# One block for token layers and MLP, early context keys and values, and new slot tables

## The diff under test

The MLP becomes a class whose four engine programs are called at the end of the engine programs of the token layers, inside the same block; its buffers take the memory of `q1`, `k1`, `v0`, `v1` and `masked` (and of `mask1` and `probsT`), its PSUM banks are those of the token layers. Layer 2 writes its keys and values into the upper halves of their tiles; layer 3 keeps context and own keys apart, each with a job of its own, so that what comes from the context waits for the context alone. Layer 0 gets eight warming matmuls, another place for the load of its weights, and a swapped order of two projections. All tables of slots are new; weighing with V is placed by a table in place of a fixed lag of 8 slots.

```diff
-L0_PLACED = [(-1, ("Mm", 0)), (-1, ("Mn", 0)), (2, ("Mm", 1)), (2, ("Mn", 1)), (3, ("V", 0)), (5, ("V", 1)), ...
+L0_PLACED = [(-1, ("Mn", 0)), (-1, ("Mm", 0)), (2, ("Mn", 1)), (2, ("Mm", 1)), (4, ("V", 0)), (5, ("V", 1)), ...
-L0_PACE = (3, 2)
+L0_PACE = (4, 1)
...
                 sp.dma_start(c_sb[:, b, :], a["ctx"][b]).then_inc(c_loaded[b], 16)
+                if b == 0:
+                    sp.dma_start(w_sb[:, :, :], a["l0_weights"]).then_inc(w_loaded, 16)
                 sp.dma_start(core.x[:, b, :], a["x"][b]).then_inc(x_loaded[b], 16)
...
-            act.dma_start(w_sb[:, :, :], a["l0_weights"]).then_inc(w_loaded, 16)
...
+            def spin(count):
+                for _ in range(count):
+                    pe.matmul(sc[0][:, 0:P], identity[:, :], identity[:, :], start=True, stop=True)
+            pe.wait_ge(made, 2)
+            spin(4)
             pe.wait_ge(w_loaded, 16)
             pe.wait_ge(core.cols_loaded, 16)
...
-            pe.wait_ge(made, 2)
+            spin(4)
...
-PLACED = [..., (3, 5, ("k", 4, 0)), (3, 5, ("k", 4, 2)), ..., (4, 9, ("k", 5, 0)), ..., (4, 13, ("k", 5, 1)), ...]
+PLACED = [..., (3, 4, ("k", 4, 3, 0)), (3, 4, ("k", 4, 3, 1)), ..., (4, 8, ("k", 5, 1, 0)), ..., (4, 13, ("k", 5, 0, 0)), ...]
-LO_PACE = [(1, 4), (3, 3), (3, 3), (4, 1), (4, 4), (3, 2)]
+LO_PACE = [(1, 3), (3, 2), (4, 3), (2, 3), (2, 3), (3, 4)]
+WEIGHED_AT = [9, 12, 17, 20, 25, 28, 32, 35, 40, 43, 48, 52, 56, 60, 65, 68, 73, 76, 80, 84]
...
-            return TURNED_BY_ACT[tile(t)[0]][t % 2]
+            return TURNED_BY_ACT[tile(t)[0]][t % TOGETHER]
...
-            first = s - WEIGH_LAG * TOGETHER
-            return [first] if first % TOGETHER == 0 and 0 <= first < TILES else []
+            return [n * TOGETHER for n, slot in enumerate(WEIGHED_AT) if slot == s]
...
-                return k_sb[e % 2][:, 0:DC * GP].rearrange("p (c b k) -> p c b k", c=DC, b=G)
-            return k_sb[e % 2][:, :].rearrange("p (c b k) -> p c b k", c=DC, b=G)
+                return k_sb[e % 2][:, DC * GP:].rearrange("p (c b k) -> p c b k", c=DC, b=G)
+            return k_sb[e % 2][:, :].rearrange("p (n c b k) -> p n c b k", n=2, c=DC, b=G)
...
+        def from_context(job):
+            return job[0] in "kv" and (job[3:] or (0,))[0] == 0
...
-                if kind == "q" or (layer == 3 and (kind == "k" or kind == "v" and job[3] == 1)):
+                if kind == "q" or kind in "kv" and not from_context(job):
                     jobs.wait_kept(pe, mm_kept, [("x", e, b) for b in range(G)])
...
-                    for n in range(2 if layer == 3 else 1):
-                        last = core.project(pe, to[:, n * GP:(n + 1) * GP], k_weight, slice(job[2] * P, (job[2] + 1) * P), (cT, xT)[n])
+                    last = core.project(pe, to[:, 0:GP], k_weight, slice(job[2] * P, (job[2] + 1) * P), cT if from_context(job) else xT)
...
+            mlp.sync(sp)        # at the end of each engine's program
...
+            pe.wait_ge(max_done, TILES)
+            jobs.wait_kept(pe, mm_kept, [("r", 5, b) for b in range(G)])
+            mlp.tensor(pe, down_free)
...
+            jobs.wait_kept(act, mm_kept, [("u", f) for f in range(mlp.EARLY)])
+            mlp.scalar(act)
...
+            mlp.vector(dve)
...
+            mlp.gpsimd(pool)
```

More of the change, by code:

```diff
@@ L41 @@
 TOGETHER = 4
-WEIGH_LAG = 2
 TURNED = 8
@@ L652 @@
[L652 to L660, removed]
+PLACED = [(0, 0, ("x", 1, 0)), (0, 1, ("v", 0, 1, 0)), (0, 1, ("v", 0, 0, 0)), (0, 1, ("x", 1, 1)), (0, 4, ("q", 1, 0)), (0, 7, ("v", 1, 1, 0)),
[16 rows of a table added]
@@ new lines @@
+SPLITS = [(0, 0, ("ctx", 1), ("v", 0, 0, 0)), (0, 6, ("k2", 0), None), (0, 8, ("k2", 1), None), (0, 12, ("v2", 0), ("k", 1, 0)),
[6 rows of a table added]
+LO_PACE = [(1, 3), (3, 2), (4, 3), (2, 3), (2, 3), (3, 4)]
+TURNED_BY_ACT = [[True, False, True, False], [True, False, False, True], [False, False, False, True], [True, False, False, False],
+                 [True, True, False, False], [True, False, True, True]]
+KEPT_BY_ACT = {("k", 2, 0), ("k", 2, 1), ("k", 2, 2), ("k", 3, 1), ("k", 3, 2), ("k", 3, 3), ("k", 4, 0, 0), ("k", 4, 0, 1), ("k", 4, 1, 0),
[3 rows of a table added]
@@ L663, in at, with __init__, sync, tensor @@
+WEIGHED_AT = [9, 12, 17, 20, 25, 28, 32, 35, 40, 43, 48, 52, 56, 60, 65, 68, 73, 76, 80, 84]
+HI_BY_ACT = {("ctx", 1), ("ctx", 4), ("ctx", 5), ("down0", 0), ("down0", 1), ("k2", 0), ("k2", 1), ("k3", 1), ("o2", 0), ("o2", 1), ("o3", 0),
+             ("q2", 0), ("q2", 1), ("q3", 0), ("up0", 0), ("up0", 1), ("up1", 0), ("up1", 1), ("v2", 1), ("v3", 1)}
+RESIDUAL_LEAD = 3
+NORMS = {2: ((0, 2), (0, 5), (0, 9)), 3: ((1, 1), (1, 2), (1, 4))}
 def at(session, slot):
     return FIRST[max(0, session)] + slot if session >= 0 else -1
-def token_layers(core, r):
+class Mlp:
+    PARTS = 4
+    FP = F // P // PARTS
+    ORDER = [("up", 0), ("up", 1), ("down", 0), ("up", 2), ("down", 1), ("up", 3), ("down", 2), ("down", 3)]
+    EARLY = 8
+    LOADS = ("up2", "down1", "up3", "down2", "down3")
+    def __init__(self, nc, core, out, banks, h, hT, down_bias, y):
+        self.core, self.out = core, out
+        self.up, self.down = banks
+        self.h, self.hT, self.down_bias, self.y = h, hT, down_bias, y
+        sem = lambda name: nc.alloc_semaphore(f"m_{name}")
+        self.bias_loaded = sem("bias_loaded")
+        self.up_done, self.gelu_done, self.h_hi_done, self.h_kept = (sem(n) for n in ("up_done", "gelu_done", "h_hi_done", "h_kept"))
+        self.down_done, self.residual_ready, self.result = (sem(n) for n in ("down_done", "residual_ready", "result"))
+        FP = self.FP
+        self.outlives = {"down1": (self.up_done, FP), "up3": (self.up_done, 2 * FP), "down2": (self.down_done, B), "down3": (self.up_done, 3 * FP)}
+    def sync(self, sp):
+        core = self.core
+        sp.dma_start(self.down_bias, core.a["rows4"].partition_broadcast(P)).then_inc(self.bias_loaded, 16)
+        for name in self.LOADS:
+            for n in range(2):
+                core.stream.load(sp, (name, n))
+        for b in range(B):
+            sp.wait_ge(self.result, b + 1)
+            sp.dma_start(self.out[b], self.y[:, b, :]).then_inc(core.stored, 16)
+        sp.wait_ge(core.stored, 16 * B)
+    def tensor(self, pe, down_free):
+        core, FP, hT, up, down = self.core, self.FP, self.hT, self.up, self.down
+        rT = core.xT, core.cT
+        for kind, part in self.ORDER:
+            name = f"{kind}{part}"
+            pe.wait_ge(core.stream.lo_done, core.stream.split_by((name, 1)))
+            hi, lo = (chunks(t[:, :], DC) for t in core.weight(name))
+            if kind == "up":
+                for n in range(FP):
+                    f = part * FP + n
+                    at_least(pe, self.gelu_done, f - 3)
+                    for g in range(GROUPS):
+                        if g or f >= self.EARLY:
+                            last = core.project(pe, up[f % 4][:, g * GP:(g + 1) * GP], (hi, lo), slice(n * P, (n + 1) * P), rT[g])
+                    last.then_inc(self.up_done, 1)
+            else:
+                if part == 0:
+                    down_free(pe)
+                for b in range(B):
+                    tokens = slice(b * P, (b + 1) * P)
+                    for n in range(FP):
+                        if b == 0:
+                            pe.wait_ge(self.h_kept, part * FP + n + 1)
+                        last = split_product(pe, down[b][:, :], hT[0][:, part % 2, n, tokens], hT[1][:, part % 2, n, tokens], hi[:, n, :], lo[:, n, :],
+                                             part == 0 and n == 0, part == self.PARTS - 1 and n == FP - 1)
+                    last.then_inc(self.down_done, 1)
+    def scalar(self, act):
+        core, h, up = self.core, self.h, self.up
+        for f in range(F // P):
+            at_least(act, self.h_kept, f - 1)
+            early = GP if f < self.EARLY else 0
+            if early:
+                act.activation(h[:, f % 2, 0:GP], core.up_early[:, f, :], ACT.Gelu_apprx_tanh)
+            act.wait_ge(self.up_done, f + 1)
+            act.activation(h[:, f % 2, early:], up[f % 4][:, early:], ACT.Gelu_apprx_tanh, bias=core.col("up", f)).then_inc(self.gelu_done, 1)
+    def vector(self, dve):
+        core, FP, h, hT = self.core, self.FP, self.h, self.hT
+        def split_weight(name):
+            if name in self.outlives:
+                dve.wait_ge(*self.outlives[name])
+            for n in range(2):
+                core.stream.make_hi(dve, (name, n))
+        def split_h(part):
+            at_least(dve, self.down_done, B * (part - 1))
+            for n in range(FP):
+                f = part * FP + n
+                dve.wait_ge(self.gelu_done, f + 1)
+                dve.tensor_copy(hT[0][:, part % 2, n, :], h[:, f % 2, :]).then_inc(self.h_hi_done, 1)
+                dve.wait_ge(self.h_hi_done, f + 1)
```

(159 more changed lines are left out.)

13 lines of the change are left out of this document (5 added, 8 removed), and 45 rows, old and new, of tables (KEPT_BY_ACT, PLACED, SPLITS).

## What the kernel has to compute

```python
# layer 0: instance norm over channels, 1x1 convolutions, one head
A  = softmax(Mn.T @ Mm);  x = Wo @ (Ml @ A.T) + bo + x
# layer 1: 32 query heads, 8 key heads; keys and values from ctx; layernorm(out + x) * gamma + beta
# layer 2: 16 heads; keys and values from layernorm(ctx); x = x + tanh(gate) * out
# layer 3: 16 heads; keys and values from concatenate([ctx, x]) (256 keys), queries from x
kmat, v = kv_projection(concatenate([ctx, x], axis=1))
attn_out = attention(q(x), kmat, v) @ out_w + out_b + x
out = rmsnorm(attn_out) * postnorm_w
out = gelu(out @ mlp_w1 + mlp_b1) @ mlp_w2 + mlp_b2 + x
```

## The kernel as it stood

| what | us |
|---|---|
| time, median of 3 runs (range) | 446.26 (445.59 to 446.51) |
| time of the profiled execution | 444.66 |
| its span, slowest core (all: 437.7 to 442.9) | 442.9 |
| TensorE busy | 389.6 (88%) |
| VectorE busy | 271.4 (61%) |
| GpSimd busy | 239.0 (54%) |
| ScalarE busy | 224.0 (51%) |

### One profiled run, no edit

The page is one execution under the profiler, slowest core; times in us unless marked ns, Lnnn a source line. Parts: engine busy times, 40 slices in busy tenths (PEclk is TensorE's granted clock), DMA queues, the critical chain, the costliest instruction groups (busy, mean ns, idle before and its releaser), DMA issues. The chain is left out here.

```text
span 442.9 us, 9302 instructions; the slowest of 8 cores (437.7 to 442.9 us)
## 1 busy us (share of the span) xinstructions
PE 389.6 (88%) x3260; PEld 327.8 (74%) x3260; DVE 271.4 (61%) x1047; ACT 224.0 (51%) x748; POOL 239.0 (54%) x218
## 2 busy tenths in 40 slices
PE   2699995888689999878999999998889958999997
PEld 1366685777578887676889788986658957898985
DVE  2787555887897687647433775457884269783402
ACT  2686635897766759447444665428473402210100
POOL 3378650787963445766351466468884077555000
PEclk9999999799969999969999999999999997999999
DMA  7403226220510000242120011120200133340002
GB/s 200 162 1 114 78 96 152 77 96 2 190 49 4 1 1 3 95 166 97 49 96 2 1 48 51 47 96 2 96 1 1 19 101 102 135 145 1 1 0 95
DMA packets 9517, 29.64 MB, mean 67 GB/s; under 512 B 1152, under 2 KB 1280, under 8 KB 9472
## 3 DMA queue, kind: packets, MB, share of 16 engines
q1 hardware_dynamic: 9184, 28.77, 20.0%
q10 hardware_dynamic: 288, 0.28, 0.4%
HBM read 28.00 MB, written 1.05 MB: 66 GB/s over the span
## 5 line engine op out<-in xcount | busy, mean ns | idle before, releaser
L1211 POOL TENSOR_TENSOR t_probs<-t_probs,t_recip 128x512 f32<-128x512 f32 x80 | 85.6, 1074 | 79.3 <-DVE t_recip L1091 79.0
L162 POOL TENSOR_TENSOR w_lo<-stage,w_hi 128x512 fp32r<-128x512 f32 (+1 forms) x75 | 99.8, 1355 | 37.0 <-DVE w_hi L155 21.8
L1009 ACT ACTIVATE t_probs<-t_masked,t_neg_max 128x128 f32<-128x128 f32 (+1 forms) x256 | 106.2, 418 | 15.5 <-DVE t_neg_max L1084 15.5
L1084 DVE CUSTOM_DVE_ANT_0 t_masked<-t_sc,mask 128x128 f32<-128x128 f32 (+1 forms) x256 | 67.2, 319 | 13.2 <-issue 13.0
L911 PE MATMUL t_mm<-identity,t_probs 128*128 128x128 f32 x320 | 51.4, 291 | 17.7 <-POOL t_probs L1211 17.6
L911 PEld LDWEIGHTS t_mm<-identity,t_probs 128*128 128x128 f32 x320 | 36.9, 146 | 28.8 <-POOL t_probs L1211 23.1
L1009 ACT ACTIVATION_READ_ACCUMULATOR t_probs<-t_masked,t_neg_max 128x1 f32 x256 | 48.5, 189 | 0.0
L73 PE MATMUL t_mm<-xT_hi,w_hi 128*128 128x256 f32 x144 | 42.5, 295 | 0.8 <-DVE xT_lo L1042 0.8
L74 PE MATMUL t_mm<-xT_lo,w_hi 128*128 128x256 f32 x144 | 41.3, 287 | 0.0
L75 PE MATMUL t_mm<-xT_hi,w_lo 128*128 128x256 f32 x144 | 41.2, 286 | 0.0
L155 DVE CAST w_hi<-stage 128x512 fp32r<-128x512 f32 (+1 forms) x45 | 29.0, 693 | 12.9 <-DMA stage<-in_weights 12.1
(11 more groups left out here) (198 smaller groups left out, 1005.9 us busy)
## 6 DMA issues: line engine op xcount, KB each, us to landing
stage<-in_weights SPq DMA_DIRECT2D x37, 512.0 KB, 3.4
stage<-in_ctxT SPq DMA_DIRECT2D x4, 512.0 KB, 3.9
l_c_sb<-in_ctx SPq DMA_DIRECT2D x4, 256.0 KB, 8.0
x_cur<-in_x SPq DMA_DIRECT2D x4, 256.0 KB, 8.4
r<-in_ctx SPq DMA_DIRECT2D x2, 512.0 KB, 8.4
out<-m_y SPq DMA_DIRECT2D x4, 256.0 KB, 2.0
t_rows<-in_rows SPq DMA_DIRECT2D x1, 896.0 KB, 6.7
t_rows<-in_rows SPq DMA_DIRECT2D x1, 768.0 KB, 3.9
```

What stands on the lines that cost most here:

```text
L162: pool.tensor_tensor(lo, source(self.stage(n)), as_f32(hi), ALU.subtract).then_inc(self.lo_done, 1)
L1009: last = act.activation(probs[:, t % RING, cols], masked[:, t % RING, cols], ACT.Exp, scale=-1.0, bias=neg_max[:, t % RING, n:n + 1], accu ...
L1084: last = dve.tensor_tensor_reduce(out=masked[:, t % RING, cols], in0=sc[t % TOGETHER][:, cols], in1=mask, scale=-1.0, scalar=-MASKED, op0= ...
L1211: pool.tensor_tensor(p, p, recip[:, t % RING, 0:H].unsqueeze(2).to_broadcast([P, H, BANK // H]), ALU.mult).then_inc(scaled, 1)
```

## A guess before measuring

The prediction took TensorE to bound the kernel, busy for 389.6 of 442.9 us, so only its idle or resulting slow time could be won. Sum: 446.3 - 8 - 4 - 0.5 = 433.8 us; predicted 434 us, range 428 to 441.

## Measured

New time over old: 0.9521, so faster.

The changed kernel takes 425.52 us, median of 4 runs (from 423.62), where the kernel before took 446.38 us on the same chip. The ratio is 0.9521, with a 95% interval of 0.9480 to 0.9562: 21 us less. One of the four runs, at 439.8 us, had one die at a lower clock and is left out of the ratio. The profiled execution took 423.62 us with a span of 421.5 us on its slowest core.

A forecast was written before the change was run, and what follows sets the result against it.

The forecast's parts named there:

- The seam: Between token layers and MLP: one block closes TensorE's gap, minus 6.2 us, and about minus 2 us around it; minus 8.
- the token layers' term: In the token layers: context keys and values computed earlier fill TensorE's waits, recovering a fifth; minus 4 us.
- a fifth of those 22 us: TensorE's token-layer waits: 17.6 us in 20 pieces for GpSimd's normalised probabilities, 4.2 us once for x_cur; a fifth recovered.
- The term for layer 0: At the start, where TensorE first works after 7.7 us: warming matmuls and the new order give minus 0.5 us.
- The rival named in the prediction: Layers 1 and 2: new tables crowd VectorE and ScalarE, probability waits reach some 28 us, giving 448 us; chance slower 0.05.

## Looking back

### Why the prediction was right about the direction and wrong about the size

The forecast was 434 us, range 428 to 441, from three terms: 8 us less at the seam, 4 us less in the token layers, 0.5 us less in layer 0. The measured time is 425.5 us, outside the range.

The seam was right. The prediction said that the load, rounded by VectorE only after the MLP's own block had begun, kept TensorE waiting 6.2 us, and that one block would remove this and some 2 us around it. With the one block alone the kernel took 437.4 us, ratio 0.9766, and the stretch from the first up to the first down product fell from 20.2 to 11.6 us, as in the changed kernel. The 2 us can be read in the trace: TensorE's busy time in this stretch fell from 13.9 to 11.5 us (medians of the eight cores). Taken away alone, though, the half clock behind the hole was worth little. With matmuls put into the hole, two cores kept the full clock and gained 0.9 us against the median before, within the spread of its cores, since VectorE then set the pace.

The step that failed is the size of the token layers' term, "I estimate that a fifth of those 22 us is recovered: minus 4". The six sessions lost 16.0 us. Of these, 12.6 us are in sessions 1 and 2, layer 1's second half of the batch and layer 2's first, from 88.2 to 75.6 us. The fifth had no row behind it, and it was too small for the waits that it was meant for: those for probabilities fell from 17.6 to 10.2 us and that for x_cur from 4.2 to 0.2 us, 11.4 of the 22 us and not 4. The waits were not an even spread: two single holes, 4.6 us for probabilities and 4.2 us for x_cur, made 8.8 of the 12.4 us that TensorE stood idle in sessions 1 and 2. The 22 us also left out slow work. The granted clock was 0.94 and 0.90 in sessions 1 and 2 and 1.00 after, and 4 of the 12.6 us were TensorE's own busy time for the same matmuls, about 2 us for each stretch of 6.8 us at 1.2 GHz. The prediction counted such slow stretches at the seam only. The Trainium skill (TensorE: Matmul & The Clock Gate, section Terms) puts the penalty of time at the lower clock at about that time multiplied by the share of pulses left out, here half of it; worked out from this, an estimate is 3.4 us for each 6.8 us. The traces here show less, about 2 us in the sessions, where TensorE was busy for only 5.5 and 5.6 us of the two stretches (slowest core); the measurement decides.

The mechanism given for this term was at most a part of it. The prediction said that context keys and values computed earlier would fill the holes. With three such jobs and one turning of x moved to the start of session 1, and layer 2's keys and values in the upper halves of their tiles, which allows it, the kernel before took 448.5 us, ratio 1.0034: the 4.6 us hole closed and the waits turned up behind it. The other new place for such work, layer 3's context keys made apart from its own keys, was never run alone. The sessions that it touches lost 1.1, 0.0 and 1.2 us (sessions 3, 4 and 5).

Most of the gain needs the other new tables too. The changed kernel with the tables of before for weighing, copies, roundings, paces and norms, and everything else as changed, took 436.3 us, 10.6 us more; sessions 1 and 2 went back by 9.3 us, and a wait of 5.0 us for the split output stood where the changed kernel waits 0.5 us. Six of these seven tables place work of VectorE, ScalarE and GpSimd, and one places TensorE's weighing with V. One entry is shown to matter: with the last weighing of session 1 one slot earlier and one job behind it, the kernel before took 445.5 us, ratio 0.9965, where the job alone gave 448.2 us, ratio 1.0031. So the main cause of the measured 21 us is twofold: 8.7 us from the one block at the seam, and 12.6 us in sessions 1 and 2, of which 3.3 us come with the new slots of projections and roundings and the new layouts under the old tables, and 9.3 us only with the seven tables on top of it. The remaining sessions add 3.4 us, and the new layer 0 takes about as much away. How the 9.3 us divide among the tables is open, and so is what the new tables would give with the old order of projections, which was not run.

The term for layer 0, half a microsecond less, had the wrong sign. The changed kernel with the old layer 0 took 421.9 us, ratio 0.9445 against 0.9521, so the new layer 0 costs about 3.4 us. The rows show one part: both first projections now wait for the normalised x, where the one that needs only the context used to run meanwhile, and the first scores come 0.6 us later (median of eight cores). The prediction had counted the warming matmuls and the new order as a gain, without asking what the swapped order does to the first job in the queue.

The rival named in the prediction, that the new tables crowd VectorE and ScalarE and lengthen the waits for probabilities from 17.6 to 28 us, did not happen: they fell to 10.2 us, although ScalarE's busy time rose from 224.0 to 233.1 us.

### What to carry to other kernels

Where an engine program ends with its block, look at what the next block loads and rounds first: if the engines that do it stood idle across the seam, joining the blocks gives that time back at once, and it can be tested alone. In a tightly placed schedule, a wait named in the profile is the last link of a chain. Here, moving jobs or one rounding, in three trials, only moved the wait. So size a new table by the whole idle time of the stretch and by its granted clock, and ask which engine's table starts the chain earlier. A large gain of a many-part change can hide a part that costs: put each stage's part back once.

### What the runs showed that I had not expected

Three holes of TensorE of 4.2 to 7.1 us each went with a stretch of 6.8 us or more at the granted 1.2 GHz, on all eight cores of the kernel before: the clock fell before the hole ended. After the change no core shows such a stretch between session 1 and the end of the MLP; in session 0 all eight still have one of 3.4 or 6.8 us. What it cost depended on what else held TensorE up: about 2 us in sessions 1 and 2, and 0.9 us or less at the seam, where VectorE set the pace.

The warming matmuls at the start did not keep the clock up: on six cores of the changed kernel it fell again between 10 and 24 us, which it did on no core of the kernel before.

VectorE ran slower in stretches where GpSimd was making low parts of weights: the low part of the gelu took 1.67 us there and 0.69 us a few us later, in both kernels. No run isolated this overlap. After the change it costs nothing at the seam, since TensorE no longer waits there.
